# Combine stage of a gated two-layer block: VectorE and GpSimd in pairs of batches, and the product one batch behind

## The diff under test

VectorE and GpSimd take two batches per turn. GpSimd makes both deviations of a pair with one pair of operations and then starts two gathers; eight gathers run ahead, and all eight are started before the first deviation. ScalarE scales rows four batches ahead, into four buffers. TensorE issues the context's spectrum and the row's spectrum of b and then the product of b-1, with the bias matmul first in the accumulation, before the wait for the copied spectrum; that copy (xfT) has two buffers. VectorE copies indices and sums two at a time, and places each reduction of the earlier pair among the operations of the present one. octets yields b, its place r in a group of eight and the group's number h, as quads does with four.

```diff
-    AHEAD = 4
+    AHEAD = 8
...
+    u = sb("u", [P, 4, D])
...
-    xfT = sb("xfT", [P, DC * P])
+    xfT = sb("xfT", [P, 2, DC * P])
...
-    prod = sb("prod", [P, DX])
-    pc = sb("pc", [P, 1])
-    st, mv, ve, rs = sb("st", [P, 6]), sb("mv", [P, 2, 2]), sb("ve", [P, 1]), sb("rs", [P, 2])
+    prod = sb("prod", [P, 2, DX])
+    pc = sb("pc", [P, 2])
+    st, mv, ve, rs = sb("st", [P, 2, 6]), sb("mv", [P, 2, 2]), sb("ve", [P, 2]), sb("rs", [P, 2])
...
-            def gather(b, r):
-                pool.wait_ge(ats, b + 1)
+            half2 = K.half[:, 0:1].broadcast_to([P, 2])
+
+            def gather(b, r, pr):
+                pool.wait_ge(ats, pr + 1)
...
-            def deviation(b, p):
+            def deviations(b, pr):
                 if not first(b, 1):
-                    pool.wait_ge(rss, b)
-                pool.wait_ge(mvs, b + 1)
+                    pool.wait_ge(rss, pr)
+                pool.wait_ge(mvs, b + 2)
                 pool.sem_inc(K.passed, 1)
-                pool.tensor_scalar(ve[:, :], mv[:, p, 1:2], LN_EPS, 1.0, ALU.add, ALU.mult).then_inc(ves, 1)
-                pool.wait_ge(ves, b + 1)
-                if not first(b, 2):
-                    pool.wait_ge(xhs, b - 1)
-                pool.tensor_tensor(rs[:, p:p + 1], ve[:, :], K.half[:, :], ALU.pow).then_inc(rss, 1)
+                pool.tensor_scalar(ve[:, :], mv[:, :, 1], LN_EPS, 1.0, ALU.add, ALU.mult).then_inc(ves, 1)
+                pool.wait_ge(ves, pr + 1)
+                if not first(b, 1):
+                    pool.wait_ge(xhs, b)
+                pool.tensor_tensor(rs[:, :], ve[:, :], half2, ALU.pow).then_inc(rss, 1)
 
             for r in range(AHEAD):
-                gather(r, r)
-            deviation(0, 0)
-            for b, r, h in quads(pool, n):
-                if not last(b, n, 1):
-                    deviation(b + 1, (r + 1) % 2)
+                gather(r, r, r // 2)
+            deviations(0, 0)
+            for b, r, h in octets(pool, n):
+                if r % 2:
+                    continue
+                pr = 4 * h + r // 2
+                if not last(b, n, 2):
+                    deviations(b + 2, pr + 1)
                 if not last(b, n, AHEAD):
-                    gather(b + AHEAD, r)
+                    gather(b + AHEAD, r, pr + AHEAD // 2)
+                    gather(b + AHEAD + 1, r + 1, pr + AHEAD // 2)
 
...
-            def spectra(b, p, h):
+            def context_spectrum(b, p, h):
...
-                if not first(b, 1):
-                    product(b - 1, 1 - p)
+
+            def row_spectrum(b, p):
                 pe.wait_ge(xhs, b + 1)
                 if not first(b, 2):
                     pe.wait_ge(xfs, b - 1)
...
             def product(b, p):
-                pe.wait_ge(xfs, b + 1)
                 if not first(b, 2):
                     pe.wait_ge(prods, b - 1)
+                pe.matmul(gb[p][:, 0:DX], dc[:, :], brow[:, :], start=True, stop=False)
+                pe.wait_ge(xfs, b + 1)
                 for c in range(DC):
-                    pe.matmul(gb[p][:, 0:DX], xfT[:, c * P:(c + 1) * P], gm[:, c, :], start=c == 0, stop=False)
-                pe.matmul(gb[p][:, 0:DX], dc[:, :], brow[:, :], start=False, stop=True).then_inc(gmm, 1)
+                    mm = pe.matmul(gb[p][:, 0:DX], xfT[:, p, c * P:(c + 1) * P], gm[:, c, :], start=False,
+                                   stop=c == DC - 1)
+                mm.then_inc(gmm, 1)
 
             for b, p, h in steps(pe, n):
-                spectra(b, p, h)
+                context_spectrum(b, p, h)
+                row_spectrum(b, p)
+                if not first(b, 1):
+                    product(b - 1, 1 - p)
             product(n - 1, 1)
...
-                if not first(b, 2):
-                    act.wait_ge(xs, b - 1)
-                act.activation(u[:, r % 2, :], eo[:, r, :], ACT.Identity, bias=shift[:, bass.ds(b, 1)],
+                if not first(b, 4):
+                    act.wait_ge(xs, b - 3)
+                act.activation(u[:, r % 4, :], eo[:, r, :], ACT.Identity, bias=shift[:, bass.ds(b, 1)],
...
-            weigh(0, 0, 0)
-            weigh(1, 1, 0)
-            for b, r, h in quads(act, n):
+            for r in range(4):
+                weigh(r, r, 0)
+            for b, r, h in octets(act, n):
...
-                if not last(b, n, 2):
-                    weigh(b + 2, (r + 2) % AHEAD, h + (r + 2) // AHEAD)
+                if not last(b, n, 4):
+                    weigh(b + 4, (r + 4) % AHEAD, h + (r + 4) // AHEAD)
...
-                if not first(b, 1):
-                    act.wait_ge(gmm, b)
-                act.activation(xfT[:, :], xb[p][:, 0:D], ACT.Copy).then_inc(xfs, 1)
+                if not first(b, 2):
+                    act.wait_ge(gmm, b - 1)
+                act.activation(xfT[:, p, :], xb[p][:, 0:D], ACT.Copy).then_inc(xfs, 1)
...
-            def name_row(b, r):
-
-                dve.tensor_copy(at[:, r:r + 1], K.read[:, bass.ds(b, 1)]).then_inc(ats, 1)
-
-            def update(b, p):
+            def name_rows(b, r):
+
+                dve.tensor_copy(at[:, r:r + 2], K.read[:, bass.ds(b, 2)]).then_inc(ats, 1)
+
+            def update(b, k):
 
                 dve.wait_ge(us, b + 1)
-                dve.scalar_tensor_tensor(row_of(b), row_of(b), grow[:, bass.ds(b, 1)], u[:, p, :], ALU.mult, ALU.add
+                dve.scalar_tensor_tensor(row_of(b), row_of(b), grow[:, bass.ds(b, 1)], u[:, k, :], ALU.mult, ALU.add
...
-            def stats(b):
+            def stats(b, p):
                 dve.wait_ge(xs, b + 1)
-                if not first(b, 1):
-                    dve.wait_ge(mvs, b)
+                if not first(b, 2):
+                    dve.wait_ge(mvs, b - 1)
                 dve.sem_inc(K.passed, 1)
-                dve.bn_stats(st[:, :], row_of(b)).then_inc(bn, 1)
+                dve.bn_stats(st[:, p, :], row_of(b)).then_inc(bn, 1)
...
             def aggregate(b, p):
                 dve.wait_ge(bn, b + 1)
                 if not first(b, 2):
-                    dve.wait_ge(ves, b - 1)
                     dve.wait_ge(xhs, b - 1)
                 dve.sem_inc(K.passed, 1)
-                dve.bn_aggr(mv[:, p, :], st[:, :]).then_inc(mvs, 1)
-
-            def normalise(b, p):
-                dve.wait_ge(rss, b + 1)
+                dve.bn_aggr(mv[:, p, :], st[:, p, :]).then_inc(mvs, 1)
+
+            def normalise(b, p, pr):
+                dve.wait_ge(rss, pr + 1)
...
-            def reduce(b, p):
+            def reduce(b, p, pr):
                 dve.wait_ge(gmm, b + 1)
                 dve.wait_ge(cfs, b + 1)
-                if not first(b, 1):
-                    dve.wait_ge(ps, b)
-                dve.tensor_tensor_reduce(prod[:, :], gb[p][:, 0:DX], cf[:, p, :], 1.0, 0.0, ALU.mult, ALU.add,
-                                         pc[:, :]).then_inc(prods, 1)
-
-            def keep_sum(b):
-                dve.wait_ge(prods, b + 1)
-                dve.tensor_copy(K.spec[:, bass.ds(b, 1)], pc[:, :]).then_inc(ps, 1)
+                if not first(b, 2):
+                    dve.wait_ge(ps, pr)
+                    dve.wait_ge(prods, b - 1)
+                dve.tensor_tensor_reduce(prod[:, p, :], gb[p][:, 0:DX], cf[:, p, :], 1.0, 0.0, ALU.mult, ALU.add,
+                                         pc[:, p:p + 1]).then_inc(prods, 1)
+
+            def keep_sums(b):
+                dve.wait_ge(prods, b + 2)
+                dve.tensor_copy(K.spec[:, bass.ds(b, 2)], pc[:, :]).then_inc(ps, 1)
...
-            for r in range(AHEAD):
-                name_row(r, r)
+            for r in range(0, AHEAD, 2):
+                name_rows(r, r)
             dve.wait_ge(factors, 2)
-            update(0, 0)
-            stats(0)
-            aggregate(0, 0)
-            for b, r, h in quads(dve, n):
-                p = r % 2
+            for p in range(2):
+                update(p, p)
+                stats(p, p)
+            for p in range(2):
+                aggregate(p, p)
+            for b, r, h in octets(dve, n):
+                if r % 2:
+                    continue
+                pr = 4 * h + r // 2
+                k = (r + 2) % 4
                 if not last(b, n, AHEAD):
-                    name_row(b + AHEAD, r)
-                if not last(b, n, 1):
-                    update(b + 1, 1 - p)
+                    name_rows(b + AHEAD, r)
+                if not last(b, n, 2):
+                    update(b + 2, k)
                 if not first(b, 2):
-                    reduce(b - 2, p)
-                normalise(b, p)
-                if not last(b, n, 1):
-                    stats(b + 1)
+                    reduce(b - 2, 0, pr - 1)
+                normalise(b, 0, pr)
+                if not last(b, n, 2):
+                    stats(b + 2, 0)
+                    update(b + 3, k + 1)
+                normalise(b + 1, 1, pr)
+                if not last(b, n, 2):
+                    stats(b + 3, 1)
```

(19 more changed lines are left out.)

## What the kernel has to compute

```python
comb = jnp.where(kept[:, None], eout[flat], t)
factor = jnp.where(kept, pmax, jnp.ones_like(pmax))
x = x + tanh(g_ffn[0]) * (comb * factor[:, None]).reshape(B, S, D)
...
q = layernorm(x) @ Wq + bq                # reshaped to heads, time last
k = ctx @ Wk + bk
qf, kf = jnp.fft.rfft(qt), jnp.fft.rfft(kt)
c = qf.real * kf.real + 1j * -(qf.imag * kf.imag)
corr = jnp.fft.irfft(c, n=Lq)
mean_value = jnp.mean(corr, axis=(1, 2))  # over heads and features: one value per delay
weights, delay = jax.lax.top_k(mean_value, top_k)
```

## The kernel as it stood

| What | Before |
|---|---|
| Time, median of 3 runs | 3631.3 us (3625.42 to 3634.34) |
| Profiled execution: its own time, its span | 3622.83 us, 3621.2 us |
| Granted TensorE clock, mean over the span | 0.925 |
| Busy: PE, PEld, DVE, ACT, POOL | 3045.6, 2155.6, 2307.0, 1753.7, 1069.8 us |
| Gathers of the combine stage, GpSimd (L1438) | 128, together 127.9 us |

### Its profile

The page is one execution under the profiler, slowest core; times in us unless marked ns, Lnnn a source line. Parts: engine busy times, 40 slices in busy tenths (PEclk is TensorE's granted clock), DMA queues, the critical chain, the costliest instruction groups (busy, mean ns, idle before and its releaser), DMA issues. The chain is left out here.

```text
span 3621.2 us, 92630 instructions
## 1 busy us (share of the span) xinstructions
PE 3045.6 (84%) x29070; PEld 2155.6 (60%) x29070; DVE 2307.0 (64%) x5092; ACT 1753.7 (48%) x3413; POOL 1069.8 (30%) x1990
## 2 busy tenths in 40 slices
PE   3888888888888881159999999997999797999998
PEld 2666666666666660036666666664666695555554
DVE  3878787878787878832222222224777336999997
ACT  1555555555555543622222222222554235888886
POOL 2222222222222214741001111003777631333333
PEclk7999999999999995579999999998999899999999
DMA  3444444444444422232222222212433453333222
GB/s 94 123 127 118 126 119 126 119 126 118 126 116 128 118 74 97 100 105 71 59 59 70 71 73 57 53 46 69 105 106 103 106 150 85 89 90 88 87 87 64
DMA packets 429002, 348.60 MB, mean 96 GB/s; under 512 B 197459, under 2 KB 404310, under 8 KB 428886
## 3 DMA queue, kind: packets, MB, share of 16 engines
q1 hardware_dynamic: 356342, 244.19, 26.0%
q0 software_dynamic: 16096, 48.25, 4.7%
q10 hardware_dynamic: 56448, 54.54, 4.5%
HBM read 164.73 MB, written 142.77 MB: 85 GB/s over the span
## 5 line engine op out<-in xcount | busy, mean ns | idle before, releaser
L1244 PE MATMUL d_hb<-d_tT,d_w 128*128 128x512 bf16 x1920 | 465.9, 383 | 139.6 <-DMA d_tT<-parts 108.8
L1302 DVE SCALAR_TENSOR_TENSOR d_hT<-d_hb,d_hT 128x512 bf16<-128x512 f32 x320 | 221.4, 692 | 538.3 <-ACT d_hT L1282 538.3
L1256 PE MATMUL d_yb<-d_w,d_hT 128*128 128x256 bf16 x3840 | 458.4, 273 | 0.0
L1282 ACT ACTIVATE d_hT<-d_hb 128x512 bf16<-128x512 f32 x320 | 191.1, 597 | 544.9 <-PE d_hb L1244 544.7
L1256 PEld LDWEIGHTS d_yb<-d_w,d_hT 128*128 128x128 bf16 x3840 | 375.4, 98 | 95.0
L1244 PEld LDWEIGHTS d_hb<-d_tT,d_w 128*128 128x128 bf16 x1920 | 185.4, 98 | 330.4 <-issue 125.8
L669 ACT ACTIVATE a_pT<-a_st,a_maddT 128x1024 f32<-128x1024 f32 x256 | 285.1, 1114 | 163.4 <-PE a_st L527 162.9
L757 DVE TENSOR_REDUCE a_negm<-a_s 128x8 f32<-128x1024 f32 x256 | 312.0, 1219 | 47.7 <-PE a_s L513 47.7
L1866 PE MATMUL h_bank<-h_xT,h_wf 128*128 128x512 bf16 x1024 | 264.7, 381 | 16.0 <-DMA h_xT<-parts 15.9
L1878 PE MATMUL h_bank<-h_wp,h_hT 128*128 128x256 bf16 x2048 | 265.1, 273 | 0.7 <-DVE h_hT L2087 0.7
L789 DVE RECIPROCAL a_coT<-a_pv 128x256 f32<-128x256 f32 x128 | 225.0, 1758 | 44.4 <-PE a_pv L572 43.8
(11 more groups left out here) (291 smaller groups left out, 6511.8 us busy)
## 6 DMA issues: line engine op xcount, KB each, us to landing
stacked<-a_stg SPq DMA_DIRECT2D x256, 128.0 KB, 2.4
a_qst<-stacked SPq DMA_DIRECT2D x128, 192.0 KB
a_kst<-stacked SPq DMA_DIRECT2D x128, 192.0 KB
parts<-a_zeros SPq DMA_DIRECT2D x128, 160.0 KB, 2.4
eout<-d_ys ACTq DMA_DIRECT2D x40, 512.0 KB
xres<-x SPq DMA_DIRECT2D x128, 128.0 KB
a_cin<-ctx SPq DMA_DIRECT2D x128, 128.0 KB
stacked<-a_stg ACTq DMA_DIRECT2D x128, 128.0 KB, 2.2
```

Of the source, the lines that this page charges most:

```text
L1244: mm = pe.matmul(bank[:, 0:G], w1[:, ep, wp, c * FF + f * P:c * FF + (f + 1) * P], tT[:, p, tp, c, :], start=k == 0, stop=k == 5)
L1256: mm = pe.matmul(yb[s][:, 0:D], hT[:, f % RING, hp, s * P:(s + 1) * P], w2[:, ep, wp, f * D:(f + 1) * D], start=f == 0 and hp == 0 and wp ...
L1282: act.activation(hT[:, f % RING, 0, :], hb[f % 2][:, 0:G], ACT.Relu).then_inc(hh, 1)
L1302: dve.scalar_tensor_tensor(hT[:, f % RING, 1, :], hb[f % 2][:, 0:G], 0.0, hT[:, f % RING, 0, :], ALU.max, ALU.subtract).then_inc(hl, 1)
```

## Measured

New time over old: 1.0028, so close to no change.

The changed kernel takes 3641.09 us (median of 20 runs, 3633.96 to 3647.2) against 3630.72 us for the kernel before in the same measurement (20 runs, 3619.56 to 3638.37). The ratio is 1.0028, with a 95% interval from 1.0021 to 1.0036: slower by 0.28%, 10 us.

What follows compares the result with a forecast made beforehand. The prediction took a TensorE-ScalarE loop of 2.46 us per batch to bound the kernel; with the copy off the path, reduction and normalisation enter: 4.97 against 4.92 us for two batches, about 3 us more, plus 4 at the start: 3638 us, 3612 to 3660.

Steps and rivals of the forecast that it cites:

- about 7 us more: Whole kernel: 128 batches cost about 3 us more and the longer start 4 us; within 0.3% had chance 0.42.
- What bounded the kernel: Combine stage: TensorE and ScalarE close a loop per batch through the copied spectrum, 2.46 us, 315 us over 128 batches.
- What takes the gain: Combine stage: VectorE's reduction of b before normalising b+2 enters the path, 4.97 us for two batches against 4.92.
- 4.97 us: Turn of two batches: TensorE's distances between starts, then 0.04 until the reduction, 0.35 to the normalisation and its 0.41.
- The start: Start of the combine stage: four further gathers ahead of the first deviation, about 1.0 us each, lengthen it some 4 us.
- VectorE's shorter work per pair: Combine stage: GpSimd's and VectorE's shorter work per pair lies beside the loop and sets nothing.
- Faster: Weight loads hide where TensorE no longer stalls: turn 4.6 us, 20 us less, 3615 us; over 0.3% faster 0.27.
- Slower: Weight loads exposed at float32/bf16 changes: turn 5.2 us, 18 us more and 4 at the start, 3653 us; slower 0.31.

## Afterwards

### Why the prediction was right

The forecast was 3638 us, no change beyond 0.3%, with a small loss as the likeliest; measured were 3641.09 us, +0.28%. The mechanism was the forecast one. The size came out near it partly by luck: about 7 us more were forecast and 10.4 us measured, a term of 3.7 us was left out, and the interval of the measured change, 0.21 to 0.36%, reaches past 0.3%. A turn here is two batches; in each batch TensorE makes the spectrum of the row, ScalarE copies it, TensorE multiplies it (the product, with a small bias matmul), and VectorE reduces the product.

- **What bounded the kernel.** It said that before the change TensorE and ScalarE close a loop of 2.46 us per batch: spectrum, copy, product. That holds: before, the product's weight loads waited 0.44 us for the copy per batch, 56.9 us in all, and after the change no matmul waits for it.
- **What takes the gain.** It said that the reduction and the normalisation enter the path, since VectorE reduces batch b before it normalises b+2, and that two batches would take 4.97 us by starts. Measured are 4.99 us, against 4.92 us before. This is the main cause of the outcome, that nothing was gained: the copy's 0.38 us left the loop, and a chain of product, reduction (0.35 us) and normalisation (0.41 us) closed it again. Where the first reduction alone was moved behind the normalisation, the kernel took 29.7 us less than its control, with the same work; where the second reduction was also moved, behind the aggregate, 42.1 us less, at 4.35 us for two batches. With the product one batch behind and no pairs, the reduction stood in the way in every batch, and the kernel took 53.4 us more than its control. There every batch takes 2.84 us, in pairs every second one, and the others 2.15 us, so the pairs take back about what the late product costs by itself: 4.99 us for two batches, near the 4.92 of before. (These runs and their controls load the rows of two other stages in a plainer way, which moved the medians, relative to the kernel before, by 0.1% at most.)
- **Terms that were off but cancelled.** The 4.97 us were a sum of distances between starts, taken from the kernel before. Of these the first spectrum of a turn to its bias matmul took 0.64 us instead of 0.55, the first product to the context's spectrum 0.97 instead of 1.07, and the step from the normalisation to TensorE 0.05 us, which the sum left out; two others were 0.01 us shorter. That the errors came to 0.02 us together is luck.
- **The start.** It allowed 4 us for four further gathers ahead of the first deviation; the first spectrum came 4.7 us later, 11.56 us behind the first gather instead of 6.88. With four of the eight gathers put behind the first deviation the stage was 3.8 us shorter.
- **What it left out.** Where VectorE's loop of eight batches returns, VectorE stands 0.43 us without a releaser, the next reduction starts 1.40 us behind its product instead of 1.18, and, since this reduction is in the loop, the turn takes 5.37 us instead of 4.99, of which 0.13 us is won back in the next turn. Over the loop's entry (5.47), its thirteen returns and its exit (5.13) that is about 3.7 us. How the gap delays the reduction is open: by the trace VectorE stood idle for 0.47 us ahead of it, and the product had ended 0.26 us before. The forecast held that VectorE's shorter work per pair lies beside the loop; that is true of its busy time, but the return of VectorE's loop was in no term. Before, VectorE returned every four batches and the turns stayed at 2.46 us.
- **The sum in the traces.** The loss is made up of the start 4.7 us, the turns 4.0 us (62 times 0.065), the returns 3.7 us, the last product and reduction 0.6 us, less 1.5 us for a single stretched batch in the trace of before (3.94 us from product to product, where GpSimd stood idle for 2.96 us ahead of a gather): 11.5 us, against 11.6 us in the stage. The gap at the returns and the stretched batch were read from the traces and not tried.
- **The ways it could have come out otherwise.** Faster, it gave 4.6 us per turn, if weight loads hide where TensorE does not stall. An undisturbed pass is indeed shorter, 2.15 us from product to product, but only one of the two passes of a turn is undisturbed: the other waits for VectorE and takes 2.84 us, and 2.15 and 2.84 make the 4.99. Slower, it gave 5.2 us, if weight loads are exposed at each change between float32 and bf16. They are not more exposed than before: from the bias matmul to the float32 matmul behind it are 0.21 us in both kernels.

TensorE's busy share would have misled here. In the 240 us from 2520 to 2760 the kernel before shows (busy us and records of PE, PEld, DVE, ACT, POOL, then the granted clock, the share of busy DMA and GB/s):

```profile
2520.00:2760.00 240.00, 236.19 (x1073) 147.69 (x1072) 185.95 (x781) 122.02 (x293) 174.31 (x292) 1.00 0.40 106
```

the changed kernel:

```profile
2520.00:2760.00 240.00, 216.95 (x1044) 161.83 (x1042) 169.43 (x664) 118.14 (x286) 148.80 (x191) 1.00 0.35 103
```

and the one with the first reduction moved behind the normalisation and the second behind the aggregate:

```profile
2520.00:2760.00 240.00, 239.05 (x1209) 190.69 (x1207) 203.04 (x770) 131.28 (x330) 161.51 (x221) 1.00 0.41 120
```

At 236.19 of 240 us TensorE looks full before the change, and yet it does 13% more batches in the last kernel (4.92 to 4.35 us for two), at a granted clock of 1.00 in all three. The Trainium skill, in Perfetto Trace Analysis, section Identifying the Most-Contended Engine, says that matmul busy share is not a good measure of how close TensorE is to its limit; these lines agree.

### What to carry to other kernels

When an operation is moved one turn behind, walk the new loop through every engine before counting the wait that it removes: an in-order engine that consumes the late result ahead of feeding the producer closes a new loop. Here the place of one reduction in VectorE's order was worth 30 us, while the change as a whole, with its buffers, pairs and deeper gathers, came to a loss of 10 us. And work that is issued ahead on an in-order queue stands in front of the first result that this queue owes to others: four gathers moved behind the first deviation made the stage 3.8 us shorter.

### What the runs showed of the hardware

In the changed kernel a float32 weight load behind another float32 matmul starts ahead of its own matmul; the load of the bf16 bias matmul and the one behind it do not. TensorE's weight loads in one turn of the changed kernel (timeline: start, duration, engine, line, operation):

```profile
2655.45 0.40 PEld L1474 LDWEIGHTS e_bank<-e_cin,e_dft 128*128 128x128 f32 x2
...
2655.88 0.63 PEld L1481 LDWEIGHTS e_bank<-e_dft,e_xh 128*128 128x128 f32 x4
...
2656.63 0.09 PEld L1488 LDWEIGHTS e_bank<-e_brow,e_dc 3*128 3x128 bf16 x1
...
2656.84 0.73 PEld L1491 LDWEIGHTS e_bank<-e_gm,e_xfT 128*128 128x128 f32 x4
```

Their matmuls start at 2655.66, 2656.09, 2656.63 and 2656.84: the first two loads lead by 0.21 us, the other two by nothing, though the copied spectrum was ready or the constants had been there from the start of the stage. The bias matmul differs from the others in its type and in having three rows; which of the two takes the lead away was not tried. The Trainium skill, in TensorE: Matmul & The Clock Gate, section Architectural detail: the array is 16× 32×32, not 1× 128×128, says that TensorE's queue can pull weight loads ahead of matmuls in flight; the trace agrees between float32 matmuls and shows no lead at the bf16 one.

GpSimd's power operation took 614 ns for 128x1 in the kernel before and 882 ns for 128x2 in the changed kernel, but 718 ns for 128x2 in the kernel with the two reductions moved, so its recorded duration does not go by the shape alone; what else sets it was not tried.
